# Graph network with a Mamba branch: two or one of four heads of the gathered rows weighed by ScalarE, the one-hot selT made there too

**Profiler page.** The page is one execution under the profiler, slowest core; times in us unless marked ns, Lnnn a source line. Parts: engine busy times, 40 slices in busy tenths (PEclk is TensorE's granted clock), DMA queues, the critical chain, the costliest instruction groups (busy, mean ns, idle before and its releaser), DMA issues. The chain is left out here.

```text
span 5984.5 us, 59908 instructions
## 1 busy us (share of the span) xinstructions
PE 3429.3 (57%) x18569; PEld 2119.3 (35%) x18569; DVE 3298.2 (55%) x6643; ACT 1030.7 (17%) x3037; POOL 3345.5 (56%) x3365
## 2 busy tenths in 40 slices
PE   3895655777777777777456555343343433433443
PEld 3674533344444344443244444122222222222232
DVE  2886764899999999999588887000000000000015
ACT  1000001333333333333122221000000000000012
POOL 1664566666666666666411110677777777777730
PEclk7665556888888878888778887666666666666666
DMA  4333444333333333333311111333333333333331
GB/s 134 89 92 103 107 116 123 98 98 97 96 96 97 97 96 97 96 98 94 92 29 35 37 36 28 103 103 103 103 103 103 103 103 103 103 103 103 104 93 69
DMA packets 296917, 551.29 MB, mean 92 GB/s; under 512 B 110761, under 2 KB 170263, under 8 KB 296140
## 3 DMA queue, kind: packets, MB, share of 16 engines
q0 software_dynamic: 163328, 427.37, 25.8%
q1 hardware_dynamic: 133288, 120.32, 7.4%
HBM read 508.33 MB, written 38.98 MB: 91 GB/s over the span
## 5 line engine op out<-in xcount | busy, mean ns | idle before, releaser
L630 POOL DMA_INDIRECT loc_rows<-proj_rows,loc_src x1568 | 1552.7, 990 | 1061.4 <-issue 554.4
L1298 POOL DMA_INDIRECT gcn_rows<-x_scaled_rows,gcn_src x1568 | 1525.4, 973 | 605.1 <-issue 604.8
L1334 PE MATMUL gcn_psA<-gcn_rows,gcn_sel 128*48 128x256 f32 x3136 | 685.7, 617 | 1228.0 <-issue 1189.7
L1385 DVE TENSOR_TENSOR sums<-sums,gcn_psT 128x96 f32 x196 | 49.9, 255 | 1845.5 <-PE gcn_psT L1321 1845.5
L1334 PEld LDWEIGHTS gcn_psA<-gcn_rows,gcn_sel 128*48 128x48 f32 x3136 | 334.1, 196 | 1468.4 <-issue 1468.4
L722 PE MATMUL loc_psA<-loc_rows,loc_sel 128*48 128x261 f32 x3136 | 548.6, 510 | 94.3 <-DVE loc_rows L1080 92.7
L1162 DVE TENSOR_TENSOR_SCAN loc_h<-loc_decay,loc_state,loc_psB 128x250 f32<-128x250 f32 x800 | 542.8, 720 | 42.0 <-issue 36.8
L770 PE MATMUL loc_psY<-loc_hc,ident 128*128 128x500 f32 x800 | 489.7, 700 | 18.4 <-DVE loc_hc L1198 18.4
L1080 DVE TENSOR_TENSOR loc_rows<-loc_rows,loc_psw 128x2048 f32<-128x2048 f32 x196 | 447.2, 2281 | 6.7 <-ACT loc_rows L885 6.0
L1352 ACT COPY gcn_part<-gcn_psA 112x256 f32<-112x256 f32 x196 | 72.9, 372 | 1957.3 <-PE gcn_psA L1334 1957.3
L722 PEld LDWEIGHTS loc_psA<-loc_rows,loc_sel 128*48 128x48 f32 x3136 | 241.0, 160 | 389.7 <-issue 174.6
(11 more groups left out here) (257 smaller groups left out, 5685.8 us busy)
## 6 DMA issues: line engine op xcount, KB each, us to landing
loc_dstrow<-dst_sel_d SPq DMA_DIRECT2D x392, 96.0 KB
loc_rows<-proj_rows,loc_src POOLq DMA_INDIRECT x1568
gcn_rows<-x_scaled_rows,gcn_src POOLq DMA_INDIRECT x1568
proj_rows<-tab_rows SPq DMA_DIRECT2D x10, 634.8 KB
loc_tscore<-target_scores SPq DMA_DIRECT2D x392, 2.2 KB
tab_xt<-xT_d SPq DMA_DIRECT2D x10, 625.0 KB
loc_xrows<-x_d SPq DMA_DIRECT2D x10, 625.0 KB
loc_xr<-ordered_rows SPq DMA_DIRECT2D x25, 250.0 KB
```

The costliest lines, as they stand in the source:

```text
L630: pool.indirect_dma_start(rows[:, s % SLOTS, k, 0:ROW], None, S.proj, bass.IndirectOffsetOnAxis(ap=src[:, s * KB + k:s * KB + k + 1], axis ...
L1298: pool.indirect_dma_start(rows[:, s % SLOTS, k, :], None, S.x1d, bass.IndirectOffsetOnAxis(ap=src[:, s * KB + k:s * KB + k + 1], axis=0)). ...
L1334: last = nc.tensor.matmul(lane, sel[:, s % 4, k], rows[:, s % SLOTS, k], start=(k < 2), stop=(k >= KB - 2))
```

**Old kernel.**

| what | value |
|---|---|
| time, median of 3 runs | 5982.11 us (5981.96 to 5985.53) |
| the profiled execution | 5986.27 us, span 5984.5 us |
| mean granted TensorE clock | 0.725 |
| busy over the span: PE, DVE, POOL, ACT | 57%, 55%, 56%, 17% |
| histogram loop, first to last one-hot of VectorE | 161.3 to 435.5 us |
| ranks, first to last strip | 500.0 to 888.5 us |
| Mamba's scan, first to last step | 1056.7 to 2908.4 us |

**Computes.**

```python
N, E, D = 6250, 200000, 256            # NH, FOUT = 4, 64
proj = (x @ gat_w.T).reshape(n, NH, FOUT)
e = leaky_relu(s_src[src] + s_tgt[tgt], 0.2)
exp_e = exp(e - max(e))
denom = segment_sum(exp_e, tgt, n)
attn = exp_e / (denom[tgt] + 1e-16)
agg = segment_sum(proj[src] * attn[:, :, None], tgt, n)
...
deg = segment_sum(ones(E), src, n)
perm = argsort(deg + deg_noise, stable=True)
inv = argsort(perm)
y = _mamba(x[perm], ...)               # 16 states, a scan over all n rows
```

**Patch.** The one-hot selT is no longer made by VectorE as one compare, but by ScalarE in two passes: off = |dstrow + away|, then relu(1 - off). It is made in the same place of the order, two superblocks ahead. Of the four heads of 64 columns of each gathered row, VectorE weighs the first two in superblocks 0 to 48 and the first three in the others; ScalarE weighs what is left, one pass of 64 columns for each block of 128 edges and head, half of the blocks after the exponentials and half at "weigh". TensorE's sums wait for both. Three more things move: in Mamba ScalarE makes each step's decay one step earlier; the broadcast of the keys is issued a superblock later, with a further superblock ahead of the first rank; and the passage into Mamba is split in two ("retire", then "enter" a superblock later), two superblocks behind the last rank. The scatters of ordered rows now signal on two semaphores in turn, and the loads of rows to be scattered are issued at another strip.

```diff
@@ -299,6 +299,12 @@
     BC = 32
     WEIGHED, JOINED = 2, 2
+    ALONE = HBLOCKS + TILES // 2 + 4
+
+    def share(s):
+
+        return HEADS - 2 if s < ALONE else HEADS - 1
+
     def order():
         def whole(s):
@@ -322,8 +328,10 @@
         yield from whole(s)
         yield "keys", 0, 0
         yield from whole(s + 1)
+        yield "spread", 0, 0
         yield from whole(s + 2)
-        s += 3
+        yield from whole(s + 3)
+        s += 4
         for t in range(0, TILES, 2):
             yield "score", s, 0
             yield "rank", t, 0
@@ -331,10 +339,12 @@
             yield "rank", t + 1, 0
             yield "sum", s, 0
             s += 1
-        yield "enter", 0, 0
         yield from whole(s)
         yield from whole(s + 1)
-        s += 2
+        yield "retire", 0, 0
+        yield from whole(s + 2)
+        yield "enter", 0, 0
+        s += 3
         rest = [part for q in range(s, NSB) for part in whole(q)]
         rest += [("weigh", NSB, 0), ("sum", NSB, 0), ("weigh", NSB + 1, 0), ("sum", NSB + 1, 0)]
         units = [(i, n) for i in range(TURNS) for n in range(DSTATE)]
...
@@ -559,10 +571,12 @@
                     sp.dma_start(S.key.rearrange("(t p) -> t p", p=TP), keyrow[:, :]).then_inc(key_out, 16)
                     x_tiles(0)
                     x_tiles(1)
+
+                def spread_keys():
                     sp.wait_ge(key_out, 16)
                     sp.dma_start(keys[:, :], S.key.partition_broadcast(TP)).then_inc(keys_in, 16)
-                def enter():
+                def retire():
                     sp.wait_ge(pad_ready, 1)
                     sp.dma_start(xr[:, :, :], rows_of(S.xs, 0)).then_inc(x_in, 16)
                     for t, a in ((in_w, A.in_wT), (out_w, A.out_wT)):
@@ -595,12 +609,14 @@
                             degrees()
                         elif what == "keys":
                             key_rows()
-                        elif what == "rank" and j % RT == RT - 1 and j // RT + 2 < TILES // RT:
-
-                            sp.wait_ge(scattered, 16 * (j + 1))
-                            x_tiles(j // RT + 2)
-                        elif what == "enter":
-                            enter()
+                        elif what == "spread":
+                            spread_keys()
+                        elif what == "rank" and j % RT == RT - 2 and 1 <= j // RT < TILES // RT - 1:
+
+                            sp.wait_ge(scattered[(j // RT - 1) % 2], 16 * RT * ((j // RT + 1) // 2))
+                            x_tiles(j // RT + 1)
+                        elif what == "retire":
+                            retire()
                         elif what == "unit":
                             unit(j, n)
                     sp.wait_ge(stored, 16 * NCH)
@@ -636,7 +652,7 @@
                     pool.wait_ge(xrows_in[q % 2], 16 * (q // 2 + 1))
                     for t in range(q * RT, (q + 1) * RT):
                         pool.indirect_dma_start(S.xs, bass.IndirectOffsetOnAxis(ap=K.rank[:, t:t + 1], axis=0),
-                                                xrows[:, q % 2, t % RT, :], None).then_inc(scattered, 16)
+                                                xrows[:, q % 2, t % RT, :], None).then_inc(scattered[q % 2], 16)
                 def unit(i, n):
                     on, a, b, c, e = stages(i)
...
@@ -714,6 +731,7 @@
                 def sums(s):
                     pe.wait_ge(weighed, s + 1)
+                    pe.wait_ge(scaled, 2 * (s + 1))
                     if s >= 1:
                         pe.wait_ge(copied, s)
@@ -884,6 +902,26 @@
                     act.activation(psw[:, :, :], expo[:, :, :], ACT.Exp)
                     act.activation(rows[:, s % SLOTS, :, D:ROW], expo[:, :, :], ACT.Exp).then_inc(w_ready, 1)
+                def scale_rows(s, blocks):
+
+                    act.wait_ge(w_ready, s + 1)
+                    for k in blocks:
+                        for head in range(share(s), HEADS):
+                            there = rows[:, s % SLOTS, k, head * HD:(head + 1) * HD]
+                            last = act.activation(there, there, ACT.Copy, scale=rows[:, s % SLOTS, k, D + head:D + head + 1])
+                    last.then_inc(scaled, 1)
+
+                def select_rows(s, link):
+                    if s == 0:
+                        act.wait_ge(bias_ready, 1)
+                    act.wait_ge(dstrow_in[s % 2], 32 * (s // 2 + 1))
+                    if s >= 2:
+
+                        act.wait_ge(x_done, s - 1)
+                    off = dstrow[:, s % 2].bitcast(F32)
+                    link(act.activation(off, dstrow[:, s % 2], ACT.Abs, bias=away[:, s:s + 1]))
+                    act.activation(selT[:, s % 2], off, ACT.Relu, scale=-1.0, bias=1.0).then_inc(sel_ready, 1)
+
                 def copy_sums(s):
                     act.wait_ge(summed, s + 1)
                     if s >= 2:
@@ -904,20 +942,27 @@
                 def body():
                     link = Link(act, link_a)
+                    def decays(at):
+                        c, n = divmod(at, DSTATE)
+                        if n == 0:
+                            act.wait_ge(dt_ready, c + 1)
+                        if at >= 2:
+                            act.wait_ge(scanned, at - 1)
+                            m = (at - 2) % DSTATE
+                            act.copy(state[:, :, m:m + 1], h[:, m % 2, :, CH - 1:CH])
+                        for half in range(2):
+                            last = act.activation(decay[:, n % 2, half], dt[:, c % 2, half], ACT.Exp, scale=a_neg[:, half, n:n + 1])
+                        last.then_inc(decay_ready, 1)
+
                     def unit(i, n):
                         on, a, b, c, e = stages(i)
                         u = i % 2
                         if on(SCAN):
                             at = c * DSTATE + n
-                            if n == 0:
-                                act.wait_ge(dt_ready, c + 1)
-                            if at >= 2:
-                                act.wait_ge(scanned, at - 1)
-                                m = (at - 2) % DSTATE
-                                act.copy(state[:, :, m:m + 1], h[:, m % 2, :, CH - 1:CH])
-                            for half in range(2):
-                                last = act.activation(decay[:, n % 2, half], dt[:, u, half], ACT.Exp, scale=a_neg[:, half, n:n + 1])
-                            last.then_inc(decay_ready, 1)
+                            if at == 0:
+                                decays(0)
+                            if at + 1 < NCH * DSTATE:
+                                decays(at + 1)
                         if on(PROJECT) and n == 1:
                             act.wait_ge(x_turned, a + 1)
                             act.copy(xT[:, u], proj).then_inc(xT_ready, 1)
@@ -978,10 +1023,19 @@
                             act.activation(tz[:, :, :], tz[:, :, :], ACT.Copy, bias=1.0).then_inc(z_copied, 1)
                     for what, j, n in order():
-                        if what == "score":
+                        if what == "prepare":
+                            select_rows(0, link)
+                            select_rows(1, link)
+                        elif what == "score":
                             weights(j)
-                        elif what == "weigh" and 1 <= j <= NSB:
-                            copy_sums(j - 1)
+                            if j + 2 < NSB:
+                                select_rows(j + 2, link)
+                            scale_rows(j, range(HALF))
+                        elif what == "weigh":
+                            if j < NSB:
+                                scale_rows(j, range(HALF, KB))
+                            if 1 <= j <= NSB:
+                                copy_sums(j - 1)
                         elif what == "degrees":
                             degrees()
                         elif what == "keys":
@@ -1022,6 +1076,7 @@
                     link = Link(v, link_v)
                     def prepare():
+                        v.tensor_scalar(away[:, :], base[0:BOTH, :], -1.0, pidx2[:, 0:1], ALU.mult, ALU.subtract).then_inc(bias_ready, 1)
                         v.wait_ge(smax_in, 16)
                         link(v.tensor_reduce(K.smax[:, :], smaxall[:, :].rearrange("p (q h) -> p h q", h=HEADS), axis=AX.X, op=ALU.max))
                         v.tensor_copy(both[:, :, 0], K.tgt[:, :, :])
@@ -1054,12 +1109,6 @@
                             v.wait_ge(summed, s - 3)
                         v.tensor_tensor(sel[:, s % 4], spread(rel[:, :])[:, s].unsqueeze(2).to_broadcast([EP, KB, W]),
                                         K.iota[0:EP, 0:W].unsqueeze(1).to_broadcast([EP, KB, W]), ALU.is_equal)
-                        v.wait_ge(dstrow_in[s % 2], 32 * (s // 2 + 1))
-                        if s >= 2:
-
-                            v.wait_ge(x_done, s - 1)
```

(29 more changed lines are left out.)

**Predicted.** VectorE was taken to set the pace in the attention and Mamba block. Gains of 120 us in Mamba, 50 in the ranks, 30 in the passages and 10 in the histogram sum to 210: 5982 - 210 = 5772 us, range 5700 to 5870.

**Effect.** Change in run time: -2.8%.

The changed kernel takes 5814.67 us (5812.03 to 5815.99) against 5982.66 us: the ratio is 0.9718, with a 95% interval of 0.9703 to 0.9733, so it is faster by 168 us. The profiled execution has a span of 5812.1 us at a mean granted clock of 0.737.

A forecast was written before the change was run, and what follows sets the result against it.

The forecast's parts named there:

- VectorE sets the pace in Mamba: Mamba: VectorE busy 1602 of 1700 us; 1.1 us freed in each of 147 superblocks, 163 us, three quarters gained, 120 us.
- GpSimd and TensorE come close behind: Mamba: both engines nearly as loaded as VectorE, and sums wait for two engines, so only three quarters of 163 us.
- ScalarE has room: Mamba: ScalarE's load rises from 5.2 to about 8.3 us of the 14.2 us per superblock, which fits.
- strongest way to a slower kernel: In-order ScalarE delays scalings, sums and gather ring; 0.3 us lost per 196 superblocks, about 6040 us; slower: chance 0.05.
- The wait of 106 us before selT moves to ScalarE: Ahead of Mamba: VectorE's idle on the target rows' transfer passes to ScalarE, with a superblock's slack; ranks gain 50 us.
- The passages get superblocks beside their waits: Key broadcast and Mamba setup: superblocks placed beside them fill VectorE's idle time, gaining 30 us.
- The histogram (10 us): Histogram stretch, where TensorE is busy 260 of 300 us: a gain of 10 us.

**Why the direction and the range held, and the sum was put together wrongly.**

The kernel went from 5982.7 to 5814.7 us, 168 us less; forecast were 210 less, 5772 us, in a range of 5700 to 5870. The main cause is not the work moved off VectorE: with the new order of the work alone and nothing moved to ScalarE the kernel takes 5884.7 us, 96 us less than the kernel before beside it (5980.2 us). Two parts of that order make all of these 96 us, namely decays made a step earlier in Mamba and loads of rows to be scattered that no longer hold up SyncE's list in the ranks (the 50 strips ahead of Mamba): with these two undone it takes 5986.4 us. They were undone together, and their shares are told apart by the stage in which each acts. The offload adds the other 70 us, 37 in the Mamba scan and the rest mostly ahead of it.

**VectorE sets the pace in Mamba, and the offload frees 163 us of it, of which three quarters come out (120 us).** That VectorE sets the pace held for the kernel before, where it is busy 1749 of 1854 us from the first to the last scan step (the scan stage). The amount freed was set too high: for 147 superblocks at 1.1 us, where the scan stage of the changed kernel holds 129. VectorE's busy time there fell by 148.5 us, from 1749 to 1600, and the offload by itself freed 129 us of this (1729 to 1600). The outcome, 100 us, looks like the forecast of 120, but is made of other things, so that it came close is luck. 59 of it come from making each decay one step earlier: the scan stage takes 1848 us without that and without the new place of the loads, and 1789 us with both, and the loads are issued in the ranks only. VectorE's wait for decays there was 38 us and goes to none, and its wait for the next step's input, which TensorE spreads to it by a small matmul, falls from 45.5 to 32 us. The forecast gave that edit no term at all, though it could be read ahead of time: the scan was kept waiting by ScalarE's list, in which the decay stood behind the projections. The offload itself brought 37 us of the 129 that it freed, under a third and not three quarters. selT alone or the weighing alone brings the same, 40 and 34 us, so they don't add. The last 4 us come with the rest of the new order, which leaves Mamba two superblocks fewer.

**"GpSimd and TensorE come close behind."** This was the right caution, too lightly priced. TensorE's part is shown: with half of the sums over edges left out the scan stage falls from 1752 to 1692 us and VectorE's wait for the spread input from 101 to 43.5 us, with ScalarE and GpSimd doing the same work as before. TensorE is busy only 78% of the stage (1360 of 1754 us), so it isn't full on average; what counts is that the small matmul that the scan needs next stands in TensorE's list behind the sums and projections. The caution left out ScalarE, which has a part in how late that list runs (below).

**ScalarE has room.** By its load this held; by its order it did not. The load was forecast at 8.3 us a superblock, and the trace has 979 us for 118 superblocks, 8.3 us. Four scalings took 1.05 us, where 0.23 us each was the estimate. The page "ScalarE: Activation LUTs" of the Trainium skill (What ACT_TABLE_LOAD costs) gives a pass with a per-partition operand as about 280 ns and 0.833 ns a column, and an overlap of about 93 ns back to back. An estimate from these figures of the page is 333 ns for 64 columns, 706 ns for 512 and 0.24 us from one scaling to the next. The trace agrees: 334 and 706 ns, and (1.05 - 0.334) / 3 = 0.24 us from one scaling to the next. The forecast's strongest way to a slower kernel was that ScalarE's order makes the sums late and costs more than it saves. It came in part, and cost less than the whole offload saves. In the scan stage TensorE waited 6.5 us for ScalarE with nothing moved there, 13 or 15 us with selT or the weighing moved alone, and 67 us with both, 41 of them for ScalarE's copy of the last sums. Of VectorE's 101 us for the spread input, 63 go back to such a wait of TensorE; with only one of the two moved it was 16 us, of 64 or 49. That is where the traces see the second offload go, which freed 62 to 67 us of VectorE and brought nothing in the scan. It was not tested by itself: with the copy moved ahead of half of the scalings TensorE waited 37 us for the scalings instead, and the scan stage stayed at 1752 us.

**The wait of 106 us before selT moves to ScalarE, where there is slack (50 us in the ranks).** The size was close (56 us), the mechanism failed. VectorE's wait in the ranks was removed before selT moved at all, by an edit that the forecast didn't name: SyncE used to wait for scatters issued a moment ago, 255 us in all, and issued the target rows only after that. The ranks held 60 of the 106 us; 38 more stood between histogram and ranks, and brought nothing there (64.5 us before, 66.3 after). With the loads tied to the group of scatters before, SyncE waits 63 us, VectorE's wait for target rows falls from 60 us to none with selT still on VectorE, and the ranks from 388 to 351 us. With the old place of the loads VectorE's wait is 68 us again and the ranks are 396 us. The offload adds 19 us in the ranks, where ScalarE now waits 25 us, once, for target rows. The page "DMA: Bandwidth & Descriptors" of the Trainium skill (Rules for kernel authors) says to issue a DMA early and wait on its semaphore late; the trace agrees, with SyncE's wait down from 255 to 63 us. Here the transfer that was waited for too soon and the one that came late were two different ones.

**The passages get superblocks beside their waits (30 us).** This term missed: they took 232.7 us before and 232.6 after. VectorE's idle time was filled, but with waits for rows. In the passage into Mamba, before and then in the changed kernel:

```profile
DVE loc_score L1069 <- DMA loc_rows<-proj_rows,loc_src: 47.7, 9, 6.2
DVE loc_x_w L1128 <- DMA ordered_rows<-loc_xrows,rank: 27.5, 1, 27.5
DVE loc_conv_w L1134 <- DMA loc_a_log<-a_log_d: 11.7, 1, 11.7
```

```profile
DVE loc_score L1118 <- DMA loc_rows<-proj_rows,loc_src: 80.9, 14, 12.0
...
DVE loc_x_w L1179 <- DMA ordered_rows<-loc_xrows,rank: 5.3, 1, 5.3
```

And GpSimd's waits in that stretch of the changed kernel, where "issue" is the gaps between its gathers:

```profile
POOL loc_rows L646 <- issue: 35.2, 116, 0.3
...
POOL loc_rows L646 <- PE loc_psA L740: 1.2, 4, 0.3
```

GpSimd is busy 129 of these 167 us, with 35 us of gaps between gathers and 1 us of waiting for a free slot. So the gathers pace this passage by the trace, though no run changed them. In the passage from histogram to ranks GpSimd is busy only 28 of 58 us, and what sets its length stays open. With the passages and the key broadcast in their new places, the loads and decays as before and nothing offloaded, the kernel took 5986.4 us against 5980.0 for the kernel before: the passages brought nothing.

**The histogram (10 us).** It held by sum: 9 us. It comes from the weighing: the stage takes 265 us with it, with and without selT moved, and 272 to 275 without it. TensorE limits it: with half of the sums left out it is 233 us.

So the step that failed is the reading of the diff: the sum priced the offload and the filled passages and left two small edits of the order, worth 96 us, unpriced. Too large an expectation of the offload made up for them, so the total fell into the range by luck in part.

**What to carry to other kernels.**

When work is moved off the busiest engine, look at which small operation of the next engine it waits for, and what stands ahead of it in that engine's list: here selT or the weighing moved alone gained 34 to 40 us in the scan and both together 37, because VectorE then waited for TensorE's small matmul, and TensorE for ScalarE. An engine that takes over work has to be early enough for those that wait for it, not only idle enough (ScalarE was busy 1069 of 1754 us). An engine that only issues transfers is a list as well; a wait for something recent in it holds back every later transfer. Price each reordering of a diff by the wait that it touches, and undo it by itself before crediting the headline.

**What the runs showed of the hardware.**

With half of the sums left out the histogram stage ran faster (265 to 233 us) although TensorE's granted clock was lower. The stretch of the changed kernel, and then of that one:

```profile
140.00:425.00 285.00, 261.81 (x2260) 207.95 (x2262) 218.75 (x337) 116.26 (x423) 204.20 (x165) 0.61 0.37 95
```

```profile
140.00:395.00 255.00, 230.79 (x2121) 193.05 (x2121) 218.81 (x337) 116.57 (x424) 194.64 (x161) 0.50 0.39 104
```

The mean granted clock fell from 0.61, a mix of both levels, to 0.50, the level of 1.2 GHz throughout, and TensorE was busy 231 of 255 instead of 262 of 285 us.

The two levels can be seen in single pieces of work in Mamba. In the changed kernel the 16 matmuls of a superblock's sums took 3.72 us where TensorE had just stood idle for 2.16 us, and 1.97 us where it had been busy without a gap for the 3.3 us before. The granted clock was 0.50 (1.2 GHz) in the first stretch and 1.00 (2.4 GHz) in the second:

```profile
1613.70:1617.40 3.70, 3.68 (x17) 1.70 (x17) 2.46 (x5) 1.65 (x5) 3.15 (x3) 0.50 0.43 112
```

```profile
1708.30:1710.30 2.00, 2.00 (x18) 0.98 (x18) 0.08 (x1) 0.58 (x1) 0.00 (x0) 1.00 0.00 0
```
